# Masks, scans, values and row numbers of an attention and expert kernel: fewer and other operations

### Which function is being tuned?

```python
# x, ctx: (32, 128, 128) f32; 16 heads of 8
def xattn(queries, ctx):                    # causal linear attention
    q, k, v = queries @ Wq + bq, ctx @ Wk + bk, ctx @ Wv + bv
    qp, kp = elu(q) + 1, elu(k) + 1
    res = scan over t of  sums += k_t v_t ;  out_t = sums . q_t
    Z = cumsum(qp, axis=1)
    return (res / Z) @ Wo + bo
x = x + xattn(layernorm(x), ctx)

def ffn(h):                                 # 8 experts, 2 of them per token
    bids = sigmoid(h @ conf_w.T + conf_b) * wealth
    top, chosen = top_k(bids, 2);  weight = softmax(top)
    return sum over the two chosen e of weight * down_e(silu(gate_e h) * up_e h)
x = x + ffn(layernorm(x))
```

### What was edited?

The two mask operations of a batch become one, over both diagonals, with the scores of one head group at a pitch of 256 columns in PSUM instead of 192. The four scans of a unit become one, whose multiplier `running` is zero at the first column of each batch. The first half of the values is written by ScalarE, and its bias is added by a TensorE product. In the last unit and the one before it, GpSimd's scatters, TensorE's `values` of batch 1 and VectorE's table of full tiles change places. The sync engine reads eight row numbers and three weight columns at a time, and the high and low weights of a single tile come in one transfer.

```diff
+        running = sb("running", [P, UB * L])
-        w_hi = sb("w_hi", [P, E * W], F16)
-        w_lo = sb("w_lo", [P, E * W], F16)
+        w_both = sb("w_both", [P, 2, E * W], F16)
+        w_hi = w_both[:, 0, :]
+        w_lo = w_both[:, 1, :]
...
@@ sync
+            def table_values(entries, top):
+                _, values = nc.values_load_multi_w_load_instructions(
+                    entries, engines=(mybir.EngineType.SP,), min_val=0, max_val=top,
+                    skip_runtime_bounds_check_because="the table holds the smaller of its entry and this bound")
+                return values
...
-                at = sp.value_load(row_at[0:1, bass.ds(i, 1)], min_val=0, max_val=E * REGION)
+                if i % 8 == 0:
+                    at_rows[:] = table_values(row_at[0:1, i:i + 8], E * REGION)
+                at = at_rows[i % 8]
...
-                col = sp.value_load(cols_at[0:1, 1 + PAIRS + j:2 + PAIRS + j], min_val=0, max_val=(E - 1) * 3 * I)
-                held = single_w[j]
-                sp.dma_start(held[:, 0:W1], w_hi[:, bass.ds(col, W1)]).then_inc(single_loaded[j], 16)
-                sp.dma_start(held[:, W1:2 * W1], w_lo[:, bass.ds(col, W1)]).then_inc(single_loaded[j], 16)
+                if j % 3 == 0:
+                    single_cols[:] = table_values(cols_at[0:1, 1 + PAIRS + j:4 + PAIRS + j], (E - 1) * 3 * I)
+                sp.dma_start(single_w[j].rearrange("p (h c) -> p h c", h=2), w_both[:, :, bass.ds(single_cols[j % 3], W1)]).then_inc(single_loaded[j], 16)
...
@@ gpsimd, body(u, par)
                 if last(u):
-                    dispatch(u - 2, [0, 1])
+                    dispatch(u - 2, [0])
                 if not first(u):
                     tail(u - 1)
-                if u >= 2 and not last(u):
+                if u == UNITS - 2:
+                    dispatch(u - 2, range(UB))
+                    tail_weights(u - 1, 1 - par)
+                elif u >= 2 and not last(u):
...
                 elif u >= 2:
-                    dispatch(u - 2, [2, 3])
+                    dispatch(u - 2, range(1, UB))
                     tail_weights(u - 1, 1 - par)
...
+            made(pool.memset(running[:], 1.0))
+            made(pool.memset(running[:].rearrange("p (b t) -> p b t", b=UB)[:, :, 0:1], 0.0))
...
             tail_rows(UNITS - 2, (UNITS - 2) % 2)
-            dispatch(UNITS - 2, range(UB - 1))
+            dispatch(UNITS - 2, range(UB // 2))
             tail(UNITS - 1)
-            dispatch(UNITS - 2, range(UB - 1, UB))
+            dispatch(UNITS - 2, range(UB // 2, UB))
...
@@ scalar
+            def front_v0(u, par):
+
+                act.wait_ge(v_ps, 2 * u + 1)
...
+                    act.wait_ge(av_done, UB * (u - 1))
+                for a in range(2):
+                    rows = slice(a * CH, a * CH + CH)
+                    src = value_bank(u, 0)[rows, :].rearrange("p (c g a k) -> p c g a k", g=RJ, a=2, k=HD)[:, :, :, a, :]
+                    act.activation(Vexp[par][rows, 0:NCH // 2, :, a * HD:(a + 1) * HD], src, ACT.Copy).then_inc(vexp0_done, 1)
...
             def body(u, par):
                 off_scores(u, 0)
+                if not first(u) and not last(u):
+                    front_v0(u + 1, 1 - par)
                 for m in range(3):
                     weights(u, par, m)
+                if first(u):
+                    front_v0(1, 1)
...
-                if last(u):
-                    off_scores(u, 2)
                 if not first(u):
                     tail_norm(u - 1, 1 - par)
-                if not last(u):
-                    off_scores(u, 2)
+                off_scores(u, 2)
...
@@ vector
-            def front_v(u, par):
-                for half in range(2):
...
+            def front_v1(u, par):
+                dve.wait_ge(v_ps, 2 * u + 2)
...
-                for b in range(UB):
-                    cols = slice(b * L, (b + 1) * L)
-                    dve.tensor_tensor_scan(Z[:, cols], ones[:], qT[par][:, cols], 0.0, ALU.mult, ALU.subtract).then_inc(z_done, 1)
+                dve.tensor_tensor_scan(Z[:], running[:], qT[par][:], 0.0, ALU.mult, ALU.subtract).then_inc(z_done, 1)
...
-                for at in (0, L):
-                    dve.tensor_tensor(Pm[:, b % 2, :, at:at + CH].rearrange("p (r j) t -> p r j t", r=RG),
-                                      score_groups[:, :, :, at:at + CH],
-                                      causal[:].unsqueeze(1).unsqueeze(1).to_broadcast([P, RG, 2, CH]), ALU.mult).then_inc(diag_done, 1)
+                dve.tensor_tensor(Pm[:, b % 2].rearrange("p s (g t) -> p s g t", t=CH)[:, :, 0:3:2, :], score_diagonals,
+                                  causal[:].unsqueeze(1).unsqueeze(1).to_broadcast([P, RJ, 2, CH]), ALU.mult).then_inc(diag_done, 1)
...
@@ vector, body(u, par)
-                if last(u):
-                    full_segments()
...
-                if last(u):
-                    full_tiles()
...
                 mask_scores(u, 2)
+                if last(u):
+                    full_segments()
+                    full_tiles()
...
@@ tensor, front_values(u, par, half)
+                if half == 0:
+                    pe.matmul(value_bank(u, 0).rearrange("p (c d) -> p c d", d=D), ones[0:1, :], bv_b[0:1, :].unsqueeze(1).to_broadcast([1, NCH // 2, D]),
+                              start=True, stop=False, skip_group_check=True)
...
@@ tensor, body(u, par)
+                if last(u):
+                    values(u, par, 1)
                 if not first(u):
                     tail_x2(u - 1, 1 - par)
-                values(u, par, 1)
+                if not last(u):
+                    values(u, par, 1)
```

More of the change, by code:

```diff
@@ L35, in attention_moe_kernel @@
     SPAN = L + CH
+    SLOT = 2 * L
     IC = I // P
@@ L150, in attention_moe_kernel @@
         full_passed = sb("full_passed", [1, FULL, E])
-        full_rows = sb("full_rows", [1, FULL, E])
         full_row = sb("full_row", [1, FULL])
@@ L167, in attention_moe_kernel @@
         passed = sb("passed", [1, LATER, SEGS])
+        full_rows = passed[:].rearrange("o a s -> o (a s)")[:, 0:FULL * E].rearrange("o (a e) -> o a e", e=E)
         passed_by = sb("passed_by", [1, LATER, SEGS])
@@ L217, in attention_moe_kernel @@
         bank = [b[:] for b in low_banks] + [scores4[:, r, :] for r in range(RG)] + [b[:] for b in high_banks]
-        score_groups = scores4[:, :, 0:2 * SPAN].rearrange("p r (j t) -> p r j t", j=2)
+        score_groups = scores4[:].rearrange("p r (j t) -> p r j t", j=2)
+        score_diagonals = scores4[:].rearrange("p r (j g t) -> p (r j) g t", g=2, t=L)[:, :, :, 0:CH]
         qk_loaded = sem("qk_loaded")
@@ L242, in attention_moe_kernel @@
         kexp_done = sem("kexp_done")
-        vexp_done = sem("vexp_done")
+        cleared = sem("cleared")
+        vexp0_done = sem("vexp0_done")
+        vexp1_done = sem("vexp1_done")
         z_done = sem("z_done")
@@ L320, in attention_moe_kernel @@
         N_EARLY = 14
-        N_MADE = 34
+        N_MADE = 36
         def units(engine, body):
@@ L413, in pad @@
                     sp.dma_start(by_expert[bass.ds(at, TT), :].rearrange("(s p) r -> p s r", s=TB), pad_rows).then_inc(padded, 16)
+            def table_values(entries, top):
[3 more added lines that the diff above has]
+                return values
+            at_rows = []
             def load_tile(i, k):
@@ L435, in _ @@
             SINGLE_AT = FULL + 1
+            single_cols = []
             def load_single(j):
@@ L675, in front_keys @@
                                    scale=headmask[:, j:j + 1]).then_inc(kexp_done, 1)
+            def front_v0(u, par):
+                act.wait_ge(v_ps, 2 * u + 1)
+                if first(u):
+                    act.wait_ge(cleared, 1)
+                elif u == 1:
+                    act.wait_ge(cleared, 2)
+                else:
+                    act.wait_ge(av_done, UB * (u - 1))
[3 more added lines that the diff above has]
+                    act.activation(Vexp[par][rows, 0:NCH // 2, :, a * HD:(a + 1) * HD], src, ACT.Copy).then_inc(vexp0_done, 1)
             def z_seed(u):
-                act.wait_ge(z_done, UB * (u + 1))
+                act.wait_ge(z_done, u + 1)
                 if first(u):
@@ L766, in _ @@
             front_keys(0, 0, range(1))
+            front_v0(0, 0)
             units(act, body)
@@ L860, in elu_q @@
                 dve.scalar_tensor_tensor(qT[par][:], bank[0][:], bq_one[:], expn[:, 1, :], ALU.add, ALU.max).then_inc(qk_done, 1)
-            def front_v(u, par):
-                for half in range(2):
[L864 to L871, removed]
+            def front_v1(u, par):
+                dve.wait_ge(v_ps, 2 * u + 2)
+                for a in range(2):
+                    rows = slice(a * CH, a * CH + CH)
+                    src = value_bank(u, 1)[rows, :].rearrange("p (c g a k) -> p c g a k", g=RJ, a=2, k=HD)[:, :, :, a, :]
+                    dst = Vexp[par][rows, NCH // 2:NCH, :, a * HD:(a + 1) * HD]
```

(34 more changed lines are left out.)

### What did one profiled run look like?

The page is one execution under the profiler, slowest core; times in us unless marked ns, Lnnn a source line. Parts: engine busy times, 40 slices in busy tenths (PEclk is TensorE's granted clock), DMA queues, the critical chain, the costliest instruction groups (busy, mean ns, idle before and its releaser), DMA issues.

```text
span 363.7 us, 12299 instructions
## 1 busy us (share of the span) xinstructions
PE 297.3 (82%) x4430; PEld 246.4 (68%) x4430; DVE 276.2 (76%) x770; ACT 233.3 (64%) x464; POOL 207.9 (57%) x301
## 2 busy tenths in 40 slices
PE   8779897979798888786998989999999799997200
PEld 5466674757475656575787889999889689887200
DVE  5798999999999999993675587977656566654265
ACT  3686968778695959603558787777776567655200
POOL 6301127887869787885587757777544354463300
PEclk9899999999999999755599999999999999999855
DMA  7303130505041220110242324565775596321099
GB/s 246 146 10 141 23 127 10 183 16 189 19 155 54 86 79 17 38 39 31 48 87 67 52 46 97 150 89 165 167 197 176 163 220 146 69 66 25 15 343 340
DMA packets 47722, 39.45 MB, mean 108 GB/s; under 512 B 32550, under 2 KB 39084, under 8 KB 47664
## 3 DMA queue, kind: packets, MB, share of 16 engines
q1 hardware_dynamic: 43344, 30.20, 30.3%
q0 software_dynamic: 4320, 8.47, 7.7%
HBM read 15.16 MB, written 12.21 MB: 75 GB/s over the span
## 4 chain that ended last, share of the span: by engine, by line
DVE 31%; PE 22%; SPq 13%; POOL 10%; issue 9%; DMA 8%; ACT 5%; POOLq 0%; DVEq 0%; ACTq 0%
DVE Pm L899 7%; POOL by_expert L527 5%; SPq L432 4%; DMA xgT<-by_expert 3%; DVE Vexp L871 3%; DVE stats L823 3%; DVE w_lo L970 2%; DMA w_hi<-by_token 2%; PE bank L1360 2%; SPq L427 2%; DMA x_all<-in_x_tok_dram 2%; DVE Z L879 2%; PE bank L1362 2%; PE bank L1361 2%; PE bank L1380 2%
## 5 line engine op out<-in xcount | busy, mean ns | idle before, releaser
L616 POOL DMA_INDIRECT by_token<-y_sb,row_meta x71 | 72.3, 1018 | 60.5 <-ACT y_sb L776 44.6
L1126 DVE SCALAR_TENSOR_TENSOR hid<-scores,silu 128x512 f32<-128x512 f32 x71 | 48.4, 690 | 43.6 <-PE scores L1362 38.0
L527 POOL DMA_INDIRECT by_expert<-token_rows,rows_to x64 | 63.9, 998 | 23.1 <-issue 17.1
L785 ACT ACTIVATE silu<-bank 128x512 f32<-128x512 f32 x71 | 42.0, 597 | 30.1 <-PE bank L1362 29.4
L792 ACT ACTIVATE hid_hi<-hid 128x512 f16<-128x512 f32 x71 | 44.2, 628 | 19.6 <-DVE hid L1126 18.5
L1219 PE MATMUL scores<-qT,Kexp 32*128 32x128 f32 (+1 forms) x1024 | 40.4, 297 | 19.8 <-DVE Pm L899 17.1
L1132 DVE TENSOR_TENSOR Kexp<-hid,hid_hi 128x512 f16<-128x512 f32 x71 | 48.3, 690 | 10.3 <-ACT hid_hi L792 7.5
L1219 PEld LDWEIGHTS scores<-qT,Kexp 32*128 32x128 f32 x1024 | 35.5, 205 | 28.4 <-DVE Pm L899 24.2
L1380 PE MATMUL bank<-w_hi,hid_hi 128*128 x248 | 43.2, 219 | 0.2 <-DVE Kexp L1132 0.2
L1382 PE MATMUL bank<-w_hi,Kexp 128*128 x248 | 43.2, 219 | 0.0
L1381 PE MATMUL bank<-w_lo,hid_hi 128*128 x248 | 43.2, 219 | 0.0
(11 more groups left out here) (291 smaller groups left out, 731.3 us busy)
## 6 DMA issues: line engine op xcount, KB each, us to landing
w_raw<-in_w_pack_dram SPq DMA_DIRECT2D x8, 768.0 KB
x_all<-in_x_tok_dram SPq DMA_DIRECT2D x8, 256.0 KB, 5.6
cT<-in_ctx_t_dram SPq DMA_DIRECT2D x8, 256.0 KB, 5.5
w_hi<-by_token SPq DMA_DIRECT2D x4, 512.0 KB, 6.9
w_lo<-by_token SPq DMA_DIRECT2D x4, 512.0 KB, 7.7
out_dram<-x_all SPq DMA_DIRECT2D x8, 256.0 KB, 6.5
by_expert<-pad_row SPq DMA_DIRECT2D x9, 130.0 KB
by_token<-y_sb,row_meta POOLq DMA_INDIRECT x71
```

Of the source, the lines that this page charges most:

```text
L527: pool.indirect_dma_start(by_expert, bass.IndirectOffsetOnAxis(ap=rows_to[u % 2][:, s, b:b + 1], axis=0), token_rows[u % 2][:, b, s, :], N ...
L616: pool.indirect_dma_start(by_token, bass.IndirectOffsetOnAxis(ap=row_number[:, i % METAS, s, 1:2], axis=0), y_sb[:, k, s, :], None, bounds ...
L1126: dve.scalar_tensor_tensor(hid[:, slot, :], bank[2 + slot], 1.0 / WSCALE, silu[:, slot, :], ALU.mult, ALU.mult).then_inc(hid_done, 1)
```

### How long did it take before?

| What | Value |
|---|---|
| Time, median of 3 | 367.36 us |
| Profiled execution | 365.49 us, span 363.7 us |
| TensorE busy | 297.3 us (82%) |
| VectorE busy | 276.2 us (76%) |
| ScalarE busy | 233.3 us (64%) |
| GpSimd busy | 207.9 us (57%) |
| Granted clock, mean | 0.923 |

### What did the forecast say?

VectorE was taken to pace the attention units, a chain over GpSimd the last unit, and TensorE the tiles. Savings of 5, 3 and 2 us summed to 10 off 367.4, giving 357.5 us, between 351 and 363.5.

### Did it help?

The kernel now needs 1.1% more time.

The change did not make the kernel faster. Over 16 runs each, the kernel before has a median of 366.09 us (362.1 to 368.86) and the changed one 380.42 us (368.33 to 385.49). The ratio is 1.0111 with an interval of 1.006 to 1.0162; it leaves out the runs more than 1.5% above the fastest of their kernel, here twelve of the changed kernel's 16. TensorE's mean granted clock, which is the share of its full speed that the chip allows it, goes with the time: 0.858 to 0.887 in the twelve that took 375.01 to 385.49 us, 0.891 to 0.904 in the four that took 368.33 to 370.81. The two traces kept of the changed kernel are of executions of 384.68 and 375.42 us, so what the four shortest lost is known from their time and clock alone. The profiled execution of the changed kernel took 384.68 us, its span is 382.9 us and its mean granted clock 0.858, against 0.923 before.

A forecast was written before the change was run, and what follows sets the result against it.

The forecast's parts named there:

- I count 0.8 us a unit over six units: 5 us: Attention units: of 1.2 us VectorE relief per unit, 0.8 us counted as gained, since GpSimd becomes the limit; 5 us off.
- The saving on VectorE: Each attention unit: two value additions fewer (0.7 us), merged masks (0.3) and merged scans (0.2 to 0.3); 1.2 us of VectorE.
- Masks and scan: VectorE, each attention unit: merging four pairs of mask operations gives 0.3 us, merging four scans into one 0.2 to 0.3.
- GpSimd as the next limit: Attention units: GpSimd, with little slack counting gaps between its scatters, becomes the limit, so 0.8 us a unit is counted.
- The last unit: Last attention unit: two scatters fewer before the second normalisation give 2.5 us, batch 1 values up to 1.5; 3 us counted.
- The tiles: Tile stage, TensorE 91 to 98% busy: saved register loads and merged weight copies shorten only the few gaps; 2 us off.
- The way to the other side: Attention units: scores-to-values loop lengthens, units stay 20 us or grow 0.3 each, tiles give nothing; 369 us; slower had chance 0.05.

### Why was the prediction wrong?

The prediction was 357.5 us and faster with a chance of 0.90; measured were 380.42 us at the median and a ratio of 1.0111.

**The main cause is TensorE's granted clock.** In each attention unit (one turn of the loop, over four batches) of the changed kernel's trace it fell to half (1.2 GHz) for 6.8 us, and in five of six units again for 3.2 us; such a unit took 23.88 us at a mean clock of 0.79, where the kernel before took 20.0 us at 1.00. The two falls have different things ahead of them.

The longer fall comes behind one idle stretch of TensorE: 2.17 us of idle time within 2.8 us, ahead of the scores of batch 2. It is the relief of VectorE that made this stretch. The mask of batch 0 came about 1 us earlier, TensorE did the work behind it earlier and lost a wait of 0.91 us there. The next wait hangs on the key product, the exponential and the normalisation on ScalarE and on the mask of batch 1. None of that came earlier, so the time gained was added to that wait. Two runs show it from both sides. With eight unused matrix products put into the idle stretch, the changed kernel took 367.5 us, 12.9 us less. With two more operations on VectorE ahead of the mask of batch 0, it took 368.0 us, beside 366.6 for the kernel before on the same chip and 375.4 and 383.7 for the changed one. More work on either engine made it faster by over 10 us at the median, and in the traces of both the clock fell behind that place in no unit. The stretch makes the fall likely and not certain. In the two traces of the changed kernel it came in 11 of 12 units; with the values' first half moved alone, two units with the same 2.17 us kept the full clock.

The shorter fall has no idle time ahead of it. It begins 0.4 to 1.5 us after the start of the new bias product of the values, in 16 of the 30 units that have this product in six traces, and in none of ten like units without it. It was there in four of five units when the idle stretch was filled. One such stretch made a unit 21.19 us in place of 19.88, so about 1.3 of the 3.9 us lost in a unit go with the product. That the product brings it is read from these counts; why it does is not shown.

**The step that failed** is "I count 0.8 us a unit over six units: 5 us". It took the pace of a unit from the busy time of VectorE, found GpSimd to be the next limit, and left TensorE's speed as it was. TensorE was read as an engine with 15 to 16 busy us of 18, its added bias product of 1.05 us was put at no cost, and nothing was asked of where its idle time stood. Measured, the six units lost 22.9 us. The start, which takes in the first unit, lost 5.0 more, with 10.3 us at the half clock in place of 3.4. The trace of the kernel before had the warning: at the end of the next-to-last unit two waits of 1.11 and 1.03 us lay within 2.5 us, and the half clock followed, the same half clock that the prediction read in the last unit.

**The saving on VectorE** was a little too large: 1.2 us a unit predicted, 0.98 measured (19.41 to 18.43 us). Masks and scan, put at 0.5 to 0.6 us, gave 0.4, the values 0.6 in place of 0.7. The merged mask takes 1.22 us against 1.29 for the pair. And it is not time gained even at full clock. With the values back on VectorE, and masks and scans merged, its work fell by 0.4 us and the unit by 0.1; the full-clock units of all variants took 19.5 to 20.0 us. Next to VectorE's own work each unit is also a loop of scores, masks and normalisation across three engines; that this loop is nearly as long is my reading of the waits, and no run tried it.

**GpSimd as the next limit** shows in no trace; it worked 15.8 of the 23.9 us, and 15 to 17 of 19.9 us at full clock with the values put back, once its scatters run.

**The last unit** was forecast at 3 us and gave 3.9: the stretch from the last unit but one's attention result to the first tile took 21.98 us in place of 25.88. TensorE's wait for the second normalisation fell from 3.40 to 0.89 us, the 2.5 us that were forecast. Part of the rest is the clock, 0.66 in place of 0.50. At the same 0.50, the changed kernel with the two added VectorE operations took 23.98 us there, 1.9 less than before.

**The tiles** were forecast at 2 us and gave 5.9 (158.7 us in place of 164.6). TensorE's work there fell by 1.0 us, its gaps by 4.9. How much of it is the sync engine's shorter list was not tried alone; with the old loads and only the values moved, the tiles took 161.5 us, and in the variants with the new loads 158.0 to 160.7.

**The way to the other side** in the prediction had the bias product and the copies on ScalarE lengthen the loop by 0.3 us a unit, ending at 369 us. It had the right sign and named the right part, but by another mechanism. Taken by itself, the bias product cost 4.5 us (364.65 us with it, 360.18 without), much of it by the clock as said above. The copies on ScalarE, with VectorE's pace restored, account for about 2.7 us by the medians: that kernel took 1.5 us more than the one before beside it, the one with the product alone 1.2 us less. By the ratios, 1.0073 and 0.9953, it would be some 4 us; the two ran on different chips, and the difference is near the spread of the runs. The 0.3 us a unit was about the size of what is left once the clock is kept, not of what was lost.

**What the rest of the change is worth**: with the values alone put back, the kernel took 360.18 us, ratio 0.982 (0.9742 to 0.9897), from four runs. That is near the 357.5 us of the prediction, but its sum counted the moved values too, so this does not bear it out.

### What carries over to other kernels?

Before work is taken off the busiest engine, mark where TensorE's waits stand in one turn of the loop, and ask which of them the relief moves. A wait that is taken away ahead of one that stays is added to it, and one long wait can cost the clock where two short ones did not. If the granted clock falls after a change, fill or split the gap as a test: a kernel that gets faster with work added has a clock problem and not a work problem. Then look at each fall that is left by itself, for here a second one had no gap ahead of it and another part of the change beside it.

### What did the runs show of the hardware that was not expected?

- In the profiled unit of the changed kernel, 2.17 us of idle time in 2.8 us was followed by a half-clock stretch; 1.30 us of idle time in 2.0 us, with 0.91 us more two operations earlier, was not, in the same unit of the kernel before. With only the values moved, two units had the 2.17 us and no fall. The clock stayed down for up to 6.8 us in which TensorE was busy without a gap.
- The clock also fell with TensorE busy: with the idle stretch filled, four of five units with the bias product went to half right behind it, after less than 0.1 us of idle time in 4 us. Without this product no unit did so at that place.
- The same program on the same chip had units with one half-clock stretch (21.1 us) and with two (23.8 us). In the first profiled execution five units in a row took 23.88 or 23.89 us, so the pattern repeated from unit to unit.
- One VectorE operation over 128x1024 took 1.22 us where two over 128x512 took 1.29 together: merging saved 0.07 us, and one scan of 512 columns took 1.22 us where four of 128 took 1.28 to 1.36.
